# Causal mask of a decoder's self-attention: added by TensorE products, or by VectorE within the negated maximum

### What is the reference?

```python
logits = jnp.einsum('bhmk,bhnk->bhmn', Q, K) * math.sqrt(D_K)
causal = jnp.tril(jnp.ones((m, m), dtype=bool))
logits = jnp.where(causal[None, None], logits, -jnp.inf)
key_weights = jax.nn.softmax(logits, axis=-1)
o = jnp.einsum('bhmm,bhmv->bhmv', key_weights, V)
y = jnp.einsum('bhmv,hdv->bmd', o, P_o)
x = x + y                      # then cross-attention and the gated network
```

### Which lines change?

The mask products and the bf16 mask tile go. VectorE instead does one operation per head (`tensor_tensor_reduce`): logits plus mask, times -1, written as 128x256 to SBUF, and the minimum of it along the row, from 3e38, to `nmx`. ScalarE's exponentials read and write that SBUF tile, with scale -1.0. The tile `masked` is laid over `w_vo`, which is written later, and has room for 8 heads. Waits for exponentials on TensorE become waits for maxima. `keep_warm` reads a tile of zeros, `blank`, set by GpSimd. The mask data of the host are the same (0 or -1e30).

```diff
+HUGE = 3e38
-        mask_b = sb("mask_b", [P, 2, SQ], BF16)
+        blank = sb("blank", [P, BANK], BF16)
+        masked = w_vo[:, :, :].rearrange("p h d -> p (h d)").rearrange("p (r n) -> p r n", n=SQ)
+        RING = H * D // SQ
@@ gpsimd
+            pool.memset(blank[:, :], 0.0).then_inc(blank_done, 1)
+            pool.wait_ge(blank_done, 1)
@@ tensor: logits(g), diagonal, others
                 if g == 3:
-                    pe.wait_ge(es_done, 4)
-                for a in range(2):
-                    mask_logits(logit_bank(g)[:, a])
+                    pe.wait_ge(nmax_done, 4)
                 for j in range(2):
                     for a in range(2):
                         rows, p = slice(a * DK, (a + 1) * DK), 2 * g + j
-                        mm = pe.matmul(logit_bank(g)[:, a, j, :], qs[rows, p, :], ks[rows, p, :], start=False,
-                                       stop=(j == 1))
+                        mm = pe.matmul(logit_bank(g)[:, a, j, :], qs[rows, p, :], ks[rows, p, :], start=True,
+                                       stop=True)
@@ diagonal(k)
-                pe.wait_ge(es_done, 8)
+                pe.wait_ge(nmax_done, 8)
@@
-            pe.wait_ge(mask_done, 1)
             logits(0)
@@
-            pe.wait_ge(es_done, 12)
+            pe.wait_ge(nmax_done, 12)
@@
-            pe.wait_ge(es_done, H)
+            pe.wait_ge(nmax_done, H)
             turn_self(GROUPS - 1)
@@ scalar
-            act.wait_ge(mask_got, 16)
-            for j in range(2):
-                ins = act.activation(mask_b[:, j, :], mask_in[:, :], ACT.Copy)
-            ins.then_inc(mask_done, 1)
@@
-                    act.wait_ge(nmax_done, 2 * g + i // 2 + 1)
-                    logit = logit_bank(g)[:, i // 2, i % 2, :]
-                    act.activation(logit, logit, ACT.Exp, bias=nmx[:, 4 * g + i:4 * g + i + 1],
+                    act.wait_ge(nmax_done, 4 * g + i + 1)
+                    turned_sign = masked[:, (4 * g + i) % RING, :]
+                    act.activation(turned_sign, turned_sign, ACT.Exp, bias=nmx[:, 4 * g + i:4 * g + i + 1], scale=-1.0,
                                    accum_out=sums_s[:, 4 * g + i:4 * g + i + 1]).then_inc(es_done, 1)
@@ vector
-                cols = slice(4 * g + 2 * a, 4 * g + 2 * a + 2)
-                dve.tensor_reduce(nmx[:, cols], logit_bank(g)[:, a], AX.X, ALU.max, negate=True).then_inc(nmax_done, 1)
+                for j in range(2):
+                    i = 4 * g + 2 * a + j
+                    if i >= RING:
+                        dve.wait_ge(es_done, i - RING + 1)
+                    dve.tensor_tensor_reduce(masked[:, i % RING, :], logit_bank(g)[:, a, j, :], mask_in[:, :], -1.0, HUGE, ALU.add,
+                                             ALU.min, nmx[:, i:i + 1]).then_inc(nmax_done, 1)
@@
+            dve.wait_ge(mask_got, 16)
             for g in range(GROUPS):
@@
-            dve.wait_ge(nmax_done, 2 * GROUPS)
+            dve.wait_ge(nmax_done, H)
```

More of the change, by code:

```diff
@@ L135, in decoder_layer @@
         ident_done, identb_done = sem("ident_done"), sem("identb_done")
-        mask_done = sem("mask_done")
+        blank_done = sem("blank_done")
         ones_done, pad_done, bk_done, bv_done = sem("ones_done"), sem("pad_done"), sem("bk_done"), sem("bv_done")
@@ L362, in keep_warm @@
             def keep_warm(n, bank):
+                pe.wait_ge(blank_done, 1)
                 for _k in range(n):
-                    pe.matmul(bank, ident_b[:, :], mask_b[:, :, :].rearrange("p j n -> p (j n)"), start=True,
-                              stop=True)
+                    pe.matmul(bank, ident_b[:, :], blank[:, :], start=True, stop=True)
             pe.wait_ge(identb_done, 1)
@@ L376, in _ @@
                 pe.transpose(ps_s[:, 3 - t, 0:P], xn0[:, t, :], ident[:, :]).then_inc(xt0_mm, 1)
-            def mask_logits(bank):
-                pe.matmul(bank.rearrange("p j n -> p (j n)"), ident_b[:, :],
-                          mask_b[:, :, :].rearrange("p j n -> p (j n)"), start=True, stop=False)
             def self_q(n):
@@ L1111, in _ @@
             dve.tensor_tensor(fin[:, :], ps_t[1][:, 0:P], x2[:, :], ALU.add).then_inc(fin_done, 1)
+    mybir.codegen_inst_isa_subclasses(nc)
 def kernel(**inputs):
```

### Where does the old version spend its time?

The page is one execution under the profiler, slowest core; times in us unless marked ns, Lnnn a source line. Parts: engine busy times, 40 slices in busy tenths (PEclk is TensorE's granted clock), DMA queues, the critical chain, the costliest instruction groups (busy, mean ns, idle before and its releaser), DMA issues.

```text
span 157.9 us, 3618 instructions; the slowest of 8 cores (155.3 to 157.9 us)
## 1 busy us (share of the span) xinstructions
PE 148.4 (94%) x1057; PEld 129.3 (82%) x1057; DVE 104.8 (66%) x278; ACT 93.2 (59%) x265; POOL 23.4 (15%) x36
## 2 busy tenths in 40 slices
PE   3899999699998999999999999999999999999973
PEld 3796566488986888999999999999899999998542
DVE  1306581544797868879778778788697787654532
ACT  0510595266578597487776776876867868745010
POOL 2403364018983000000000000000000000000110
PEclk9999885999999999999999999999999999999999
DMA  3899996100000000000000000000000000000000
GB/s 66 194 409 273 295 272 190 56 0 6 0 0 0 0 4 2 0 4 2 0 4 0 2 0 4 0 0 4 2 0 2 0 4 0 0 4 0 2 0 17
DMA packets 7136, 7.18 MB, mean 45 GB/s; under 512 B 781, under 2 KB 5966, under 8 KB 7118
## 3 DMA queue, kind: packets, MB, share of 16 engines
q1 hardware_dynamic: 7118, 6.96, 15.0%
HBM read 6.89 MB, written 0.07 MB: 44 GB/s over the span
## 4 chain that ended last, share of the span: by engine, by line
PE 85%; DVE 5%; issue 3%; POOL 2%; ACT 2%; DMA 1%; DVEq 0%; POOLq 0%; ACTq 0%
PE ps_zy L558 19%; PE ps_t L548 14%; PE ps_s L535 8%; PE ps_s L539 7%; PE ps_s L536 7%; PE ps_s L558 3%; PE ps_s L396 2%; PE ps_t L428 2%; PE ps_zy L584 2%; PE ps_t L388 2%; POOL rstd L272 2%; PE ps_s L411 2%; PE ps_s L422 2%; PE ps_zy L411 1%; PE ps_zy L515 1%
## 5 line engine op out<-in xcount | busy, mean ns | idle before, releaser
L792 ACT ACTIVATE pt_hi<-ps_t 128x512 fp32r<-128x512 f32 x64 | 33.1, 517 | 26.2 <-PE ps_t L548 25.2
L984 DVE TENSOR_REDUCE mx<-ps_s 128x1 f32<-128x288 f32 (+1 forms) x64 | 35.5, 572 | 13.5 <-PE ps_s L539 13.5
L1012 DVE TENSOR_TENSOR pt_lo<-ps_t,pt_hi 128x512 fp32r<-128x512 f32 x64 | 36.1, 581 | 3.6 <-ACT pt_hi L792 3.6
L781 ACT ACTIVATE probs<-ps_s,ebias 128x512 f32<-128x512 f32 (+1 forms) x64 | 37.7, 594 | 0.3 <-issue 0.3
L548 PE MATMUL ps_t<-ident,probs 128*128 128x128 f32 (+1 forms) x208 | 33.3, 273 | 0.6 <-ACT probs L781 0.4
L548 PEld LDWEIGHTS ps_t<-ident,probs 128*128 128x128 f32 (+1 forms) x208 | 24.8, 140 | 3.8 <-issue 1.3
L558 PE MATMUL ps_zy<-pt_hi,keys_hi 128*128 128x256 f32 (+1 forms) x91 | 26.3, 289 | 0.0
L535 PE MATMUL ps_s<-ctx_hi,qf_hi 128*128 128x288 f32 (+1 forms) x64 | 25.9, 404 | 0.2 <-ACT probs L781 0.2
L558 PE MATMUL ps_zy<-pt_lo,keys_hi 128*128 128x256 f32 (+1 forms) x91 | 26.0, 285 | 0.0
L558 PE MATMUL ps_zy<-pt_hi,keys_lo 128*128 128x256 f32 (+1 forms) x91 | 25.4, 280 | 0.0
L539 PE MATMUL ps_s<-ctx_hi,qf_lo 128*128 128x288 f32 (+1 forms) x64 | 22.1, 346 | 0.0
(11 more groups left out here) (176 smaller groups left out, 206.7 us busy)
## 6 DMA issues: line engine op xcount, KB each, us to landing
ctx_raw<-in_ctx_t SPq DMA_DIRECT2D x1, 800.5 KB, 10.6
keys_raw<-in_ctx_k SPq DMA_DIRECT2D x1, 768.0 KB
w_pq<-in_pq SPq DMA_DIRECT2D x2, 256.0 KB, 5.7
w_pk<-in_pk SPq DMA_DIRECT2D x2, 256.0 KB, 6.2
w_pv<-in_pv SPq DMA_DIRECT2D x1, 512.0 KB, 7.2
w_wq<-in_wq SPq DMA_DIRECT2D x1, 512.0 KB, 8.0
w_po<-in_po SPq DMA_DIRECT2D x1, 512.0 KB, 12.0
w_wk<-in_wk_t SPq DMA_DIRECT2D x1, 512.0 KB, 7.3
```

The lines of the kernel that those rows point to most:

```text
L781: act.activation(probs[:, u % 2, CUTS[c]:CUTS[c + 1]], ps_s[:, c, 0:w], ACT.Exp, bias=ebias[:, u:u + 1], scale=TEMP, accum_out=sums[:, u, ...
L792: act.activation(hi, src, ACT.Copy).then_inc(pthi_done, 1)
L984: return dve.tensor_reduce(mx[:, u, c:c + 1], ps_s[:, c, 0:chunk_width(c)], AX.X, ALU.max)
L1012: dve.tensor_tensor(lo, src, hi.bitcast(F32), ALU.subtract).then_inc(ptlo_done, 1)
```

### How fast was the old version?

| what | value |
|---|---|
| median of 3 runs (lowest, highest) | 158.44 us (158.31, 177.77) |
| profiled execution, slowest core | 157.9 us |
| spans of the eight cores | 155.3 to 157.9 us |
| granted clock over the span, core 0, core 5 | 1.000, 0.980 |
| busy share TensorE, VectorE, ScalarE, GpSimd | 94%, 66%, 59%, 15% |
| slowest core (5), 17.0 to 20.0 us: TensorE busy, clock | 3.00 us, 0.85 |
| 20.0 to 22.6 us | 2.60 us, 0.81 |
| 22.6 to 25.0 us | 2.40 us, 0.74 |
| 25.0 to 28.3 us | 3.30 us, 0.57 |
| 28.3 to 31.0 us | 1.29 us, 1.00 |
| core 0, 25.0 to 28.3 us | 1.88 us, 1.00 |

### What was predicted before the run?

TensorE alone was taken to bound self-attention on the slowest core. Removing 2.28 us of mask products was taken as a gain of 2.0 us: 158.4 - 2.0 = 156.4 us, range 154.9 to 158.4.

### Did it help?

The edit saved 0.67% of the run time.

| | before | after |
|---|---|---|
| median | 158.44 us | 157.22 us (156.25 lowest) |
| ratio after / before, 95% interval | | 0.9933 (0.9911 to 0.9954) |
| profiled execution: slowest core | 157.9 us (core 5) | 156.0 us (core 2; core 5: 155.9) |
| profiled execution: fastest core | 155.3 us | 151.9 us |

The change makes the kernel 0.7% faster. A time is some 1.5 us above the longest span of the same execution (157.55 against 156.0 us for the profiled one).

What follows compares the result with a forecast made beforehand.

Steps and rivals of the forecast that it cites:

- 2.28 us of mask products: Self-attention on TensorE, 8.9 to 28.3 us: four pairs of products leave the chain, 0.59 + 0.43 + 0.63 + 0.63 us.
- which is earlier: TensorE's logits 3 and diagonal: they now wait for maxima instead of exponentials, said to come earlier; no size given.
- 0.45 us for each fused operation: VectorE's maxima: sixteen two-input operations, from a 415 ns row plus some 40 ns for the reduction, 7.2 us in all.
- not near 24 us: End of VectorE's last maxima: counted through in its order, near 24 us, as before the change.
- not near 26.0 us: End of TensorE's values: near 26.0 us instead of 28.3 us, still after VectorE's last maxima.
- The fear that the operation costs 1.1 us each: VectorE's fused operations: at 1.1 us each, weighting begins 5 us later, kernel 163.5 us; slower by over 2% had chance 0.08.
- their spacing of 0.45 us: ScalarE's exponentials in self-attention: they follow 0.45 us apart from SBUF as from PSUM.
- Behind 31 us nothing changes: The kernel after self-attention: nothing changes behind 31 us, within a forecast gain of 2.0 us.
- a part may be lost or gained there: Granted clock in the self-attention stretch, 0.57 to 0.85 on the slowest core, 1.00 on some: part lost or gained, unsized.

Runs made afterwards that it cites:

- a version of the kernel before: The kernel before with the rounding of the context keys moved from ScalarE to GpSimd, mask products all kept; 158.37 us, ratio 1.0011 (0.9970 to 1.0051).

### Why was the prediction right, and where it was not?

The prediction was 156.4 us, a gain of 2.0 us; measured are 157.22 us and a ratio of 0.9933, a gain of 1.1 us. Its range and its direction hold. Several of its steps do not. The measured gain is made up of 2.0 us on cores at full clock (a mean granted clock of 0.998 or more), which the shorter work of TensorE gives, less 0.9 us that the slowest core loses again, in part to a new wait behind the load of the context keys and the half clock after it.

**The main cause: TensorE is the chain of self-attention, and the change shortens it in two parts that speed up the slowest core only together.** The prediction took 2.28 us of mask products from the chain of waits and held that nothing took their place. With the products put back and all else changed, the mean span was 155.4 us (24 cores), against 155.2 us for the kernel before and 153.7 us for the changed one: without their removal nothing is gained. But with the products removed alone the ratio was 0.9994 (0.9943 to 1.0046): the removal by itself does not shorten the time either. TensorE then reaches the diagonal's products early and waits there 1.3 us for the eighth exponential. With the changed kernel's one wait at the diagonal set back from maxima to exponentials, the ratio was 0.9987 (0.9960 to 1.0014), so without this wait moved the time does not fall. On cores at full clock the parts add up instead: 154.9 us before, 154.2 us with the products gone alone, 153.7 us in the changed kernel with the wait set back, 152.9 us in the changed kernel.

**The step that the prediction passed over.** It named the new waits in half a sentence ("which is earlier") and gave them no price. The number did not suffer, since the change moves these waits. In the kernel before the wait was covered, because TensorE was still busy; its trace shows no idle time there. On core 0 the sum of the eighth exponential ended at 21.7 us and the diagonal began at 22.1 us. Counting forward would have found it: a margin of 0.4 us against 2.28 us of work taken away ahead of it.

**VectorE's cost was put too high, and the gain needed it to be lower.** The prediction set 0.45 us for each fused operation, 7.2 us in all. It measured 420 ns plus an 83 ns read of the accumulator, overlapped to 0.34 us from start to start, 5.5 us in all, the same as the eight reductions of 684 ns. VectorE ended its maxima at 21.2 us on core 5, not near 24 us, but TensorE also finished the values at 21.7 us, not near 26.0 us: the margin was 0.4 us, not the forecast 2 us. The prediction had counted on a core whose clock was 0.57 during the values, which took 3.31 us there; at full clock they took 1.82 us. VectorE works without a gap from 16.1 us to its last maxima. By an estimate from these rows, twelve operations at the forecast 0.45 us instead of 0.345 us would have ended 1.3 us later, behind the values. That the chain stayed with TensorE is in part luck with the price. The fear that the operation costs 1.1 us each fell with it.

**ScalarE's exponentials are a little slower from SBUF.** The prediction kept their spacing of 0.45 us. Each takes 496 ns on SBUF against 446 to 451 ns in PSUM on core 5, and they start 0.49 us apart. The Trainium skill, "ScalarE: Activation LUTs", section "Step-by-step: what each stage is for", holds that ScalarE writes faster to PSUM than to SBUF; this trace agrees in direction, with 45 to 50 ns for each 128x256 exponential, but source and destination moved together, so what either costs is not shown. With TensorE's waits moved to the maxima nothing on its chain was late by it, but barely: on core 5 the diagonal's exponential, which stands behind fourteen of the sixteen others in ScalarE's order, ended at 22.09 us, and the copy that VectorE does ahead of the weights at 22.18 us.

**"Behind 31 us nothing changes" is the step that failed in size.** On cores at full clock the whole change gained 154.9 - 152.9 = 2.0 us, just the forecast, which was made for the slowest core. The slowest core, which sets the time, gained 156.6 - 155.5 = 1.1 us. On the two slowest cores of the profile TensorE waits 2.1 and 3.1 us near 28 to 32 us, because ScalarE, in its program order, first waits up to 4.3 us for the context keys' load before it copies the tile that TensorE needs. Then TensorE works 4 to 7 us at half clock. With the keys' rounding moved to GpSimd the ratio fell to 0.9880 (0.9858 to 0.9902), below the changed kernel's 0.9911 to 0.9954; the same move in the kernel before gave 1.0011 (0.9970 to 1.0051). The slowest core was 1.0 us shorter with the move in the changed kernel (154.5 against 155.5 us) and not shorter in the kernel before (156.6 us both). So about 0.5% of the time, nearly half of the gain that was to be had, is lost to that wait, and the wait was created by the gain.

**The clock.** The prediction left it open ("a part may be lost or gained there"). Both sides came. In the profile before, six of eight cores were at 0.81 to 0.85 from 17 to 20 us, and some at 0.50 near 24 to 28 us. In the profile after all eight were at 1.00 from 12 to 28 us. The 0.81 can't be put down to the mask products: with them put back, and with them in a version of the kernel before, the clock stood at 1.00 from 17 to 22 us on all cores. It belongs to one unusual execution: four of its cores had a mean clock of 0.967 to 0.982, and none of the 224 cores of 28 other executions was below 0.985. The Trainium skill, "TensorE: Matmul & The Clock Gate", section "Seeing it yourself", tells of a peak-current limiter that takes a whole die to 81.2%. The trace agrees in size (0.81), but not in reach: cores 2 and 3 had it, and cores 0 and 1 of the same die did not. The half clock is tied to what TensorE did: where it waits 1.2 to 1.3 us at the diagonal, cores with a mean clock below 0.985 were 11 of 40 (products gone only) and 18 of 64 (wait set back), against 0 of 224 before and 4 of 72 in the changed kernel.

**What stays open.** Even without the wait behind the keys, some cores fall to 0.50 near 43 to 48 us, and the slowest core still is 2.2 us over the mean of those at full clock (154.5 and 152.3 us). What sets it off there was not tested. With the keys' rounding on GpSimd, cores at full clock were 0.5 to 0.6 us shorter in either kernel; the cause is open. The kernel with the products put back has one counted execution, and its comparison rests on 24 cores. The other three waits that went from exponentials to maxima were not set back one by one. The diagonal's wait could not be moved in the kernel before without also moving the exponentials out of the bank that the diagonal overwrites, so that half was tested only from the changed side.

### What carries over to other kernels?

Taking work from the bound engine pays only up to the next wait in its program: look for waits that are satisfied while the removed work still runs, count forward when each will really be ready, and move or split them with the same change. Then look at which copies of another engine, queued behind a late load, the faster engine will now reach too early. With 8 cores the slowest one sets the time, so a wait that leaves most cores alone but costs one or two of them their clock takes back a part of the gain.

### What was not expected of the hardware?

A two-input operation of VectorE with a minimum along the row, from PSUM and SBUF to SBUF, costs hardly more than a plain one: 420 ns against 415 ns for a 128x256 product, and the read of its result, 83 ns, hides behind the next one.

A short TensorE wait was followed by the lower clock on many cores. With 1.3 us ahead of the diagonal (products gone only) five of eight cores were at 0.50 within 4 us or so, with 1.2 us (one wait put back) three of eight, in each case in one profile; in the changed kernel, without the wait, all eight ran the diagonal and the values at 1.00. The kernels with the mask products, which have no wait there, still showed 0.50 near 24 us on two or three cores in a profile, so the wait is not the only way to it. In length such a wait costs 0.8 us on a core at full clock (153.7 against 152.9 us), and the mean of the slowest core went up by about as much, 0.9 us (156.4 against 155.5 us). What the clock costs beside this shows in the four executions of twelve that took 160.4 to 160.7 us, with 0.968 on the slowest core, and that these means do not hold; of the eleven of the changed kernel one such took 159.8 us.
